# Batches 0 and 1 of x normed by VectorE and turned by TensorE, with new tables for the first steps

## What was changed

Batches 0 and 1 of x no longer use the turned copy and the trip of the statistics through DRAM. VectorE norms the row-major x (norm_early, into xn_y), TensorE turns it (batch 0 into a scan bank, batch 1 into a bank), ScalarE modulates from PSUM as before, and VectorE splits (split_early). For batch 0 the q and k projections are handed over by halves of the output: ScalarE and VectorE make the HI and LO parts of one half, and its DMAs into QS and KS are issued by SyncE and, for the HI part of q, by ScalarE; the first 8 slots of scan 0 wait for the first half only. The clearing of QS_x0 moves from VectorE to GpSimd. The remaining weight splits, gate rows, modulation for the MLP, clears, last rows of ones and weight loads become table entries in steps -1 to 1, the cross weights are loaded in two pieces into x2 and x2_bias, the batch 0 context is loaded by the table, and the tables of steps -1, 0 and 1 are new on all five engines. Steps from 2 on keep their tables.

```diff
--- before.py
+++ after.py
 SP_PLAN = {
...
-    "A-1": [],
-    "A0": [("gate_a", 0, 1), ("st_c", 0, 1), ("max_x0", 0, 4), ("c_in", 0, 5), ("xT_in", 2, 6), ("mr_c", 0, 6),
-          ("x_in", 2, 6), ("gate_a", 1, 6), ("max_x1", 0, 6), ("q_x", 1, 7), ("st_x", 2, 7), ("k_x", 1, 11),
-          ("mr_x", 2, 11), ("x_in", 3, 12), ("c_in", 2, 14), ("st_c", 1, 15), ("k_y", 0, 15)],
-    "A1": [("cT_in", 0, 0), ("mr_c", 0, 0), ("max_x0", 0, 5), ("q_y0", -1, 5), ("q_y1", -1, 11)],
+    "A-1": [("c_in", 1, 7), ("cT_in", 1, 12)],
+    "A0": [],
+    "A1": [("st_x", 2, 0), ("st_x", 0, 1), ("q_x", 1, 5), ("mr_x", 2, 6), ("max_y0", -1, 6), ("xT_in", 2, 8),
+          ("w_down", -1, 9), ("x_in", 0, 11), ("max_y1", -1, 12), ("cT_in", 1, 14), ("k_y", 0, 15)],
...
-    "B0": [("xT_in", 3, 8)],
-    "B1": [("cT_in", -1, 0), ("max_x1", 0, 0), ("cT_in", 1, 3), ("st_x", 2, 3), ("k_x", 1, 8), ("q_x", 1, 11),
-          ("max_y0", -1, 12), ("mr_x", 2, 12), ("k_y", 0, 12), ("max_y1", -1, 15)],
+    "B0": [("w_cross", 0, 0), ("k_x", 0, 0), ("gates", 0, 2), ("gate_a", 0, 4), ("st_c", 0, 4), ("c_in", 1, 5),
+          ("max_x0", 0, 5), ("last_x0", 0, 6), ("w_up", 0, 7), ("x_in", 2, 7), ("gate_a", 1, 7), ("mr_c", 0, 8),
+          ("max_x1", 0, 8), ("k_x", 1, 8), ("st_x", 2, 8), ("q_x", 1, 8), ("cT_in", 1, 8), ("lasts", 0, 8), ("mr_x",
+          2, 9), ("st_c", 1, 9), ("xT_in", 2, 10), ("mr_x", 1, 10), ("mr_c", 1, 13), ("xT_in", 1, 13), ("max_x0", 1,
+          13), ("q_x", 0, 14), ("k_y", 0, 14), ("c_in", 2, 14), ("x_in", 3, 15), ("q_y0", 0, 15), ("q_y1", 0, 15),
+          ("k_x", 2, 15), ("max_x1", 1, 15)],
...
 PE_PLAN = {
...
+    "A-1": [("gate_rows", 1, 0), ("k_xa", 1, 0), ("q_xa", 1, 0), ("k_xb", 1, 0), ("q_xb", 1, 0), ("bias_rows", 1,
+          8)],
+    "A0": [("mod_m", 0, 12), ("k_xa", 1, 15), ("k_xb", 1, 15)],
+    "A1": [("out_xa", -1, 1), ("out_xb", -1, 1), ("k_ya", -1, 2), ("k_yb", -1, 4), ("T_y", -1, 7), ("q_ya", -1, 8),
+          ("q_yb", -1, 8), ("k_xa", 1, 10), ("k_xb", 1, 11), ("v_ya", -1, 11), ("q_xa", 1, 12), ("v_yb", -1, 14),
+          ("q_xb", 1, 15)],
...
+    "B-1": [("T_x", 2, 2), ("v_xa", 1, 12), ("v_xb", 1, 15)],
...
 DVE_PLAN = {
...
+    "A-1": [("stats_x", 2, 0), ("norm_x", 2, 5), ("w1", 1, 9)],
+    "A0": [("max_x0", 0, 7), ("T_x", 1, 8)],
...
+    "B0": [("mod_m", 0, 1), ("max_x1", 0, 1), ("w3", 0, 1), ("stats_c", 1, 2), ("stats_x", 2, 3), ("k_x", 1, 6),
+          ("w2", 0, 6), ("q_x", 0, 7), ("w4", 0, 8), ("q_x", 1, 14), ("pt_x0", 0, 15), ("pn_x0", 0, 15), ("po_x0",
+          0, 15), ("pt_x1", 0, 15), ("pn_x1", 0, 15), ("po_x1", 0, 15)],
...
+    "B-1": [("stats_c", 1, 6), ("k_x", 1, 10), ("gates", 1, 13)],
...
 POOL_PLAN = {
...
+    "B0": [("gate", 0, 1), ("clear0", 0, 2), ("clear2", 0, 3), ("clear4", 0, 4), ("root_c", 1, 4), ("root_x", 2, 6),
+          ("clear1", 0, 7), ("T_x", 0, 7), ("clear_V", 0, 8), ("clear3", 0, 9), ("norm_c", 0, 9), ("T_c", 0, 9),
+          ("norm_x", 2, 11), ("norm_x", 1, 11), ("root_y", 0, 14)],
+    "B1": [("T_c", 0, 3), ("T_x", 0, 4)],
...
+    "B-1": [("norm_x", 1, 0), ("root_x", 2, 9), ("root_c", 1, 13), ("x_bias", 1, 13)],
...
             sp.dma_start(bias_cols[:, :], bias).then_inc(s_bias, 16)
-            sp.dma_start(tn["x"][:, :, :], xT_in[0]).then_inc(s_tn["x"], 16)
             sp.dma_start(raw_qk, wqk).then_inc(s_raw[0], 16)
+            sp.dma_start(x_in[1][:, :, :], x[1].rearrange("(a p) c -> p a c", p=128)).then_inc(s_x[1], 16)
             sp.dma_start(raw_v, wvx).then_inc(s_raw[1], 16)
             sp.dma_start(raw_m2, wm2).then_inc(s_wm[1], 16)
             sp.dma_start(rows, rows_in).then_inc(s_rows, 16)
             for i, s in enumerate("xy"):
                 sp.dma_start(w_out[s][:, :, :], wo[i]).then_inc(s_wout, 16)
             sp.dma_start(bv[:, :, :, :], bv_rows).then_inc(s_wout, 16)
-            sp.dma_start(c_in[:, :, :], ctx_in[0].rearrange("(a p) c -> p a c", p=128)).then_inc(s_c, 16)
-            sp.dma_start(tn["c"][:, :, :], ctxT_in[0]).then_inc(s_tn["c"], 16)
-            sp.dma_start(raw_qc, wqc).then_inc(s_raw[2], 16)
-            sp.wait_ge(s_mod, 1)
-            sp.dma_start(raw_kvc, wkvc).then_inc(s_raw[3], 16)
 
             def last_row(to):
 
                 return sp.dma_start(to[63:128:64, :, :].rearrange("r (a b) n -> r a (b n)", a=4).bitcast(fp32),
                                     ones.unsqueeze(1).to_broadcast([2, 4, CB * N]))
 
+            def first_stacks():
+
+                for half in range(2):
+                    sp.wait_ge(s_zero["kx0"], 1)
+                    for c, part in ((0, HI), (2, HI), (1, LO)):
+                        sp.wait_ge(s_lo0 if part == LO else s_hi0, 2 * half + 1)
+                        sp.dma_start(KS["x"][0][c:c + 125:4, 4 * half:4 * half + 4, :].bitcast(fp32),
+                                     SK[:, part, half, :].bitcast(fp32))\
+                            .then_inc(s_load0["k"] if half == 0 else s_load["k_x"], 16)
+                    sp.wait_ge(s_zero["qx0"], 1)
+                    sp.wait_ge(s_lo0, 2 * half + 2)
+                    sp.dma_start(QS["x"][0][2:127:4, 4 * half:4 * half + 4, :].bitcast(fp32),
+                                 SQ["x"][:, LO, half, :].bitcast(fp32))\
+                        .then_inc(s_load0["q"] if half == 0 else s_load["q_x"], 16)
+
...
+            def load_cross(b):
+                sp.dma_start(raw_qc, wqc).then_inc(s_raw[2], 16)
+                for i in range(2):
+                    sp.dma_start(raw_kvc[i], wkvc[:, 512 * i:512 * (i + 1)]).then_inc(s_raw[3 + i], 16)
+
+            def load_up(b):
+                sp.wait_ge(s_gateD, 32)
+                sp.dma_start(bc_c[:, :], d_c.to_broadcast([128, H])).then_inc(s_bc, 16)
+                sp.dma_start(raw_up, wup).then_inc(s_raw[5], 16)
+
+            def load_down(b):
+                sp.dma_start(w_down[:, :, :], wdown).then_inc(s_wdown, 16)
+
...
+            def clear(i):
+                n, to = (("kx1", KS["x"][1]), ("qx1", QS["x"][1]), ("ky0", KS["y"][0]), ("ky1", KS["y"][1]),
+                         ("qy0", QS["y"][0]))[i]
+                nc.gpsimd.memset(to[:, :, :].bitcast(fp32), 0.0).then_inc(s_zero[n], 1)
+
...
+            def first_turned(to):
+                pe.wait_ge(s_xn["x"], 1)
+                for c in range(CB):
+                    for a in range(NB):
+                        last = nc.tensor.transpose(to[:, c * N + a * 128:c * N + (a + 1) * 128],
+                                                   xn["y"][:, a, c * 128:(c + 1) * 128], ident[:, :])
+                last.then_inc(s_turned0, 1)
+
...
-                    if scans is not None and s == 0:
-                        pe.wait_ge(s_load["k_" + s1], LOADS * (b1 + 1))
-                    if scans is not None and s1 == "x" and s == 0:
-                        pe.wait_ge(s_load["q_x"], LOADS * (b1 + 1))
+                    if scans is not None and s1 == "x" and b1 == 0 and s == 0:
+                        pe.wait_ge(s_load0["k"], LOADS // 2)
+                        pe.wait_ge(s_load0["q"], LOADS // 2)
+                    elif scans is not None and s == (PAIRS if s1 == "x" and b1 == 0 else 0):
+                        pe.wait_ge(s_load["k_" + s1], loaded("k_" + s1, b1 + 1))
+                        if s1 == "x":
+                            pe.wait_ge(s_load["q_x"], loaded("q_x", b1 + 1))
...
+                if k == "x" and b == 0:
+                    act.wait_ge(s_modC, 1)
+                    act.wait_ge(s_turned0, 1)
+                    src = scan_bank[1][:, :].rearrange("p (c n) -> p c n", c=CB)
...
+            def first_projected():
+
+                for half in range(2):
+                    act.wait_ge(s_half0, 1)
+                    for n, (name, dst, col) in enumerate((("k_x", SK, KXC), ("q_x", SQ["x"], QXC))):
+                        if half == 0:
+                            act.wait_ge(s_half0, n + 1)
+                            src = FIRST_HALF[name]
+                        else:
+                            src = full(act, name, 0)
+                        nc.scalar.activation(dst[:, HI, half, :], src[:, half * N:(half + 1) * N], ACT.Identity,
+                                             bias=bias_cols[:, col + half:col + half + 1]).then_inc(s_hi0, 1)
+                    act.wait_ge(s_zero["qx0"], 1)
+                    act.wait_ge(s_hi0, 2 * half + 2)
+                    for c in range(2):
+                        act.dma_start(QS["x"][0][c:c + 125:4, 4 * half:4 * half + 4, :].bitcast(fp32),
+                                      SQ["x"][:, HI, half, :].bitcast(fp32))\
+                            .then_inc(s_load0["q"] if half == 0 else s_load["q_x"], 16)
+
             def projected(name, dst, col, b):
-
+                if b == 0 and name in ("q_x", "k_x"):
+                    if name == "k_x":
+                        first_projected()
+                    return
+
...
+            def norm_early(b):
+                dve.wait_ge(s_rstd["x"], b + 1)
```

(80 more changed lines are left out.)

236 lines of the change are left out of this document (118 added, 118 removed), and 9 rows, old and new, of tables (DVE_PLAN, PE_PLAN).

## The computation

```python
c_proj = silu(c) @ W_mod + b_mod
shift_a, scale_a, gate_a, shift_m, scale_m, gate_m = split(c_proj, 6)
q, k, v = heads(((ln(x) * (1 + scale_a) + shift_a) @ W_qkv + b_qkv))
x = x + gate_a * (softmax(q @ k.T * scale) @ v @ W_proj + b_proj)
q_c, (k_c, v_c) = heads(ln(x) @ W_qc + b_qc), heads(ln(context) @ W_kvc + b_kvc)
x = x + softmax(q_c @ k_c.T * scale) @ v_c @ W_cproj + b_cproj
x = x + gate_m * (gelu((ln(x) * (1 + scale_m) + shift_m) @ W_mlp1 + b_mlp1) @ W_mlp2 + b_mlp2)
```

## The kernel as it stood

| | before |
|---|---|
| median of 3 runs | 878.57 us (877.36 to 882.67) |
| profiled execution: its own time / its span | 881.05 us / 879.1 us |
| PE busy, share of the span | 821.4 us, 93% |
| DVE busy | 622.8 us, 71% |
| ACT busy | 489.7 us, 56% |
| POOL busy | 406.5 us, 46% |
| share of the chain that ended last | PE 88%, DVE 4%, issue 2%, DMA 2%, POOL 2% |
| wait of PE for xT_x of batch 0 | 17.1 us, once |

### Its profile

One profiled execution on the slowest core, in us unless ns is written; L12 is line 12 of the kernel. 1 busy time (PEld: TensorE's weight loads), 2 busy tenths in 40 slices (PEclk: granted clock), 3 DMA queues, 4 the chain that ended last, 5 costly groups with the idle time before them and its releaser, 6 DMA issues.

```text
span 879.1 us, 19160 instructions
## 1 busy us (share of the span) xinstructions
PE 821.4 (93%) x6960; PEld 621.8 (71%) x6960; DVE 622.8 (71%) x1354; ACT 489.7 (56%) x922; POOL 406.5 (46%) x464
## 2 busy tenths in 40 slices
PE   1697899999999999999999999999999999998977
PEld 1465766777777787877777777778777777675746
DVE  3547689787887878686878788787878687855320
ACT  1233355756657575756575665757565657674431
POOL 1834333637364553636463636446363634241312
PEclk9958689999999999999999999999999999999799
DMA  7442444433434333344334353434434332211101
GB/s 246 159 139 88 127 128 132 115 124 111 124 102 129 110 107 126 110 143 109 119 116 120 116 128 92 131 103 118 129 110 137 106 110 85 63 37 60 25 1 37
DMA packets 93606, 96.10 MB, mean 109 GB/s; under 512 B 18313, under 2 KB 79882, under 8 KB 93130
## 3 DMA queue, kind: packets, MB, share of 16 engines
q1 hardware_dynamic: 93226, 94.34, 35.2%
q10 hardware_dynamic: 288, 0.54, 0.2%
HBM read 39.60 MB, written 4.33 MB: 50 GB/s over the span
## 4 chain that ended last, share of the span: by engine, by line
PE 88%; DVE 4%; issue 2%; DMA 2%; POOL 2%; ACT 1%; SPq 1%; POOLq 0%; DVEq 0%; ACTq 0%
PE bank L735 23%; PE scan L824 15%; PE pv L781 15%; PE bank L768 13%; PE bank L759 7%; PE score L834 6%; PE bank L748 6%; PE bank L714 2%; DVE MX_y L1111 1%; DVE MX_x L1111 1%; SPq L440 1%; DMA d_st_x<-ST_x 1%; ACT P L951 1%; POOL xn_y L591 1%; DVE PT L1026 0%
## 5 line engine op out<-in xcount | busy, mean ns | idle before, releaser
L951 ACT ACTIVATE P<-score 128x512 f32<-128x512 f32 x512 | 283.5, 597 | 218.3 <-PE score L834 213.8
L1111 DVE TENSOR_REDUCE MX_x<-scan 128x2 fp32r<-128x512 f32 x256 | 170.4, 679 | 73.7 <-PE scan L824 73.6
L1111 DVE TENSOR_REDUCE MX_y<-scan 128x2 fp32r<-128x512 f32 x256 | 165.4, 678 | 29.0 <-PE scan L824 27.6
L735 PE MATMUL bank<-xT_y,W 128*128 128x256 f32 x960 | 131.0, 292 | 1.1 <-DVE xT_y L1009 1.1
L768 PE MATMUL bank<-w_down,HH 128*128 128x256 f32 x512 | 127.4, 394 | 1.0 <-ACT HH L914 1.0
L735 PEld LDWEIGHTS bank<-xT_y,W 128*128 128x128 f32 x960 | 122.1, 197 | 6.8 <-issue 2.8
L824 PE MATMUL scan<-KS_x,QS_x 63*128 63x256 f32 x512 | 109.7, 330 | 9.2 <-DVE MX_x L1111 4.8
L824 PEld LDWEIGHTS scan<-KS_x,QS_x 63*128 63x128 f32 x512 | 72.3, 196 | 49.5 <-issue 26.6
L834 PE MATMUL score<-QS_y,KS_y 64*128 64x256 f32 x512 | 105.8, 319 | 1.5 <-ACT P L951 1.4
L768 PEld LDWEIGHTS bank<-w_down,HH 128*128 128x128 f32 x512 | 94.1, 193 | 18.3 <-ACT HH L914 1.2
L824 PEld LDWEIGHTS scan<-KS_y,QS_y 63*128 63x128 f32 x512 | 68.9, 189 | 47.1 <-DVE MX_y L1111 22.6
(11 more groups left out here) (115 smaller groups left out, 1248.0 us busy)
## 6 DMA issues: line engine op xcount, KB each, us to landing
KS_x<-SK SPq DMA_DIRECT2D x96, 128.0 KB, 2.1
QS_x<-SQ_x SPq DMA_DIRECT2D x96, 128.0 KB, 2.1
KS_y<-SK SPq DMA_DIRECT2D x96, 128.0 KB, 2.1
QS_y<-SQ_y SPq DMA_DIRECT2D x96, 128.0 KB, 2.1
x_in<-in_x SPq DMA_DIRECT2D x16, 256.0 KB, 3.2
tn_x<-in_xT SPq DMA_DIRECT2D x16, 256.0 KB, 4.0
c_in<-in_ctx SPq DMA_DIRECT2D x16, 256.0 KB, 4.2
tn_c<-in_ctxT SPq DMA_DIRECT2D x16, 256.0 KB, 3.8
```

What stands on the lines that cost most here:

```text
L735: last = nc.tensor.matmul(to[:, i * N:(i + 1) * N], w[p][:, c, (blk + i) * 128:(blk + i + 1) * 128], xT[k][:, q, c, :], start=(n == 0), st ...
L951: nc.scalar.activation(P[:, s % 8, :, :].rearrange("p a n -> p (a n)"), score_bank[s % 2][:, :], ACT.Exp, scale=SCALE).then_inc(s_exp, 1)
L1111: nc.vector.tensor_reduce(MX[s1][:, half, col:col + NB], scan_bank[n % NSCAN][:, :].rearrange("p (a n) -> p a n", a=NB), AXIS.X, ALU.max, ...
```

## Forecast, written ahead of the run

TensorE was taken to bound 88% of the span, with the gain at the start, where it stands still: 878.6 us, minus 19 for the earlier first scan, plus 2 given back, about 861.5 us; range 853 to 871 us.

## Timing with the edit

The kernel now needs 2.5% less time.

The changed kernel takes 858.41 us (median of 4 runs, 856.08 to 859.07) against 879.73 us for the kernel before on the same chip (877.36 to 882.67): a ratio of 0.9751, 95% interval 0.9711 to 0.979, so 21.3 us or 2.5% faster. The profiled execution took 856.08 us with a span of 854.0 us. It is the shortest of the four, and that of the kernel before took 881.05 us: the two profiles differ by 25.0 us, 3.7 us more than the medians.

The account below looks back on a forecast made before the run.

Parts of the forecast that it names:

- xT_x at about 13 us: Start, batch 0: without stores and loads through DRAM, xT_x is ready at about 13 us instead of 26.8 us.
- 8 us from there to the first scan: Start, batch 0: from xT_x ready to the first scan 8 us by halves instead of 13.55 us, starting near 21 us.
- 2 us given back: Sections A0 and B0: work from the idle start now runs there; engines have room, so a net loss of 2 us.
- From step 2 on nothing changes: Steps from 2 to the end: claimed to take the same time as before, no gain or loss.
- The rival: Section B0: crowded SyncE, VectorE and GpSimd lists delay work by more than 19 us, about 888 us; slower by over 1%: 0.04.

## Afterwards

### Why the prediction was right

The forecast was 861.5 us, 17 us less than before, with a range of 853 to 871 us. The kernel takes 858.4 us, 21.3 us less (ratio 0.9751, interval 0.9711 to 0.979).

The main cause is the start of the first scan: in the profiled executions it begins at 21.44 us instead of 40.31 us. The largest part of that is the trip of the statistics of batch 0 to DRAM and back, which no longer stands before the first projection. With that trip alone put back the norm of batch 0 began 11.0 us later, the first scan 8.7 us later, and the kernel took 870.3 us, so the trip is worth 11.9 us, with an uncertainty of about 5 us. Sending the stacks by halves is a small term: with the first scan waiting for both halves, and a cast that this delay had brought beside GpSimd's memsets moved to ScalarE, the kernel took 860.1 us, 1.7 us more. The same wait added 5.6 us (860.3 to 866.0 us) where GpSimd's clears had been moved ahead instead, along with 5.5 us more time lost to the clock; neither is well clear of the spread.

With the trip back and with the first scan waiting for the whole stacks, the kernel still took 872.6 us against 879.7. These 7.1 us cover the new order of work (tables, weight splits, clears, the path of batch 1), but also a first scan at 32.45 us, 7.9 us earlier than before: the trip ends 2.6 us earlier, batch 0 is normed, turned and split in 4.2 us instead of 6.3, and its stacks follow 3.2 us faster. How the 7.1 us divide between the two no run shows.

Point by point:

- xT_x at about 13 us. Right: 12.14 us, by a norm of 0.74 us, turning of 1.09 us, modulation of 1.02 us and a split of 0.43 + 0.69 us.
- 8 us from there to the first scan, near 21 us. The start was right (21.44 us), but the stretch took 9.3 us, and that xT_x was ready 0.9 us early made up for most of it, which is luck. The prediction counted conversions, DMA issues and landing. In the trace TensorE's own list is the bound: gate rows of 3.44 us stand first, since their weights land at 11.02 us, and after 14.53 us it has work without a gap up to the first scan. It is a narrow bound: the last DMA of the first half was issued at 18.21 us, and with the usual 2.1 us to landing the scan could have begun at about 20.3 us, an estimate. With the trip put back the landing was the bound, and the same stretch took 8.0 us (22.18 to 30.14 us).
- The new tables had no term in the sum, though the early start depends on them. With the new path of batch 0 alone in the kernel before, xT_x was ready at 12.9 us, but SyncE issued the stacks only at 21.76 us, behind a wait for the statistics of batch 1. The first scan came at 31.2 us and the kernel took 875.3 us, 3.7 us less than the kernel before beside it.
- 2 us given back. This term had the wrong sign: 19 us of an earlier scan became 21.3 us of time. Room on the engines was read from 66 to 86 us, which is mostly section B0, and not from A0, the first half of the step. In the profiled executions, which lie further apart than the medians, the first scan was 18.9 us earlier, the scan of batch 2 24.9 us earlier. More than half of the further 6.0 us lie in section B0, the second half of step 0: it took 17.9 us instead of 21.3 us, at a granted clock of 0.93 instead of 0.66. TensorE's idle time up to the scan of batch 2 fell by 17.3 us, and its busy time, for nearly the same matmuls (496 against 492), by 7.6 us, with 27.3 us instead of 54.6 us recorded at half clock. The prediction had no term for the clock. Over 97 runs of 14 kernels (the two kernels and 12 versions of them) the time of a kernel's own runs rises by 0.67 us for each us of span times (1 - granted clock), with a correlation of 0.93. That loss fell from 34.6 to 26.3 us on average, so about 0.67 x 8.3 = 5.6 us of the 21.3 us go through the clock, an estimate. This is a relation between runs; no run here set the clock by itself.
- From step 2 on nothing changes. Right: 757.31 us and 757.06 us from the first reduction of batch 2 to the end.
- The rival, holes by crowded lists at about 888 us, did not come true, but its mechanism exists. When the first scan waited 1.5 us longer, VectorE's cast of batch 1 waited for three memsets of GpSimd and took 5.68 us instead of 0.42, and the kernel took 866.2 us. With that cast on ScalarE it took 860.1 us. In the changed kernel the cast starts 3 us before the first of these memsets.

The Trainium skill says on the page "SBUF — State Buffer", section "Who interferes with whom", that VectorE's copies and casts from SBUF to SBUF can take a port pair that they share with GpSimd, that the loser of the two waits in full, and that a reduction does not contend. The traces agree on the waits: 5.68 and 4.98 us for the cast in the two kernels in which it began just before or during the first of three memsets in a row, and 0.69 us for a reduction also while memsets ran. They add that the cast waited for all three and not for one. That the port is the reason no run shows.

The Trainium skill gives on the page "TensorE: Matmul & The Clock Gate", section "Terms", a penalty of about the throttled time x (1 - K/N), K/N being the granted share of the clock, so 1 us per us of the loss as counted above. The runs here show 0.67. A likely reason, not tested, is that VectorE and ScalarE pace part of the slow stretch, where TensorE waits for them.

### What to carry to other kernels

Before you price the removal of a wait at the start, follow the first consumer's path on every in-order list, the DMA issuer's too: the same path gave 4 us under the old list order and a trip of 11 us through DRAM cost 11.9 us under the new one. Then add a term for the clock in sections that are not yet dense; here about a quarter of the gain goes through it, by the relation between runs, and later reorderings that started the first scan up to 1.7 us earlier, or cut TensorE's blocks apart, took longer with a larger clock loss (34.0 and 34.8 us against 26.3). Keep VectorE's SBUF-to-SBUF casts away from rows of GpSimd memsets, or give them to an idle ScalarE: here a shift of 1.5 us elsewhere turned 0.4 us into 5.7.

### What the hardware showed that was not expected

- The granted clock fell to half close to the first scan (before: scan at 40.3, clock at 40.5 us; after: 21.4 and 24.6 us). In the kernel before TensorE had stood idle for 3.65 us just ahead of it. In the changed kernel it had worked without a gap from 14.5 us up to the first scan and was busy 9.04 of the last 10.2 us. Extra matmuls that filled it wholly for 10 us did not lift the clock (0.55 over that stretch).
- The time at half clock is undercounted at the start. The profile has no record of the clock ahead of 30.3 us in the kernel before and of 14.3 us in the changed one, and reads 1.00 there. The durations say otherwise. Below are groups of 16 matmuls of the same form, of the two parts of the modulation: both parts in the kernel before, then the second part in the changed kernel, which lies in its stretch at half clock:

```profile
6.14 3.56 PE L686 MATMUL score<-OT,P 128*128 128x16 f32 x16 [6.14 <-DVE OT L1153]
...
31.25 1.86 PE L686 MATMUL score<-OT,P 128*128 128x16 f32 x16
```

```profile
32.56 3.52 PE score L753 x16
```

  So TensorE ran at the lower level at first in both, and the clock loss given above leaves that out. The gate rows ahead of the first projection took 3.44 us there (at 11.16 us) and 1.90 us in the kernel before (at 33.03 us).
- In the changed kernel the subtraction behind the cast of batch 1 took 1.64 us (at 28.88 us) beside two products of GpSimd, against 0.69 us for batch 0, and the products took 1.50 and 1.71 us, against 1.27 and 1.26 us in the kernel whose first scan waits for both halves, where the subtraction ran later.
- In the changed kernel the clock rose again at 41.6 us, 0.4 us behind the k projection of batch 1, one block of TensorE from 38.3 to 41.2 us. In ten kernels with the new tables and this block whole, the clock rose 0.1 to 1.8 us behind its end in eight and 9 to 10 us behind it in two. In the two kernels where the block was cut in two between scans, it rose 11 and 23 us behind the second piece, and from 41 to 60 us one of them had a mean granted clock of 0.50 against 0.98. Why is open, and so is why the block was not followed by a rise in two.
- Runs of one kernel lie up to 12 us apart with the granted clock: the kernel before took 872.5 us at 0.971 and 884.9 us at 0.954. A change of 2 us in a start like this needs more than four runs.
